# Cross-attention with image tokens: three reorderings on TensorE's in-order queue

### Which function is being tuned?

```python
q = heads(x @ W_q); k_t = heads(text @ W_k); v_t = heads(text @ W_v)      # 32 batches, S 256, C 320, 20 heads
probs_t  = softmax(q k_t^T * scale)                                       # 116 text tokens
text_out = probs_t v_t
qsem = l2norm(probs_t text);  sem = qsem l2norm(ip)^T                     # 4 image tokens
probs_ip = softmax(q k_ip^T * scale + 0.5 * sem) * spatial_mask
out = (text_out + probs_ip v_ip) @ W_out + b_out + x                      # all in float32
```

### Which lines change?

The turned head outputs of a tile now go into PSUM ahead of the products with the image values, as the start of the accumulation rather than its end. Those of the third tile are moved one piece earlier, beside the transposes of the image probabilities, into the other half of the bank. The maxima are turned by a product with an fp32r identity in place of an fp32 transpose. In slot 1 the products of unit s-7 are moved from the end of the slot to just behind the transposes of the keys.

```diff
+TILE2_AT = S
+        ident_r = sb("ident_r", [P, P], f32r)
-        nm_parts = sb("nm_parts", [P, 2, QB, NM_ROWS])
+        nm_parts = sb("nm_parts", [P, 2, QB, NM_ROWS], f32r)
...
+            def head_outputs(b, m, at):
+                for q in range(QB):
+                    last = mm(sharedP[0:ROWS[m], at + q * P:at + (q + 1) * P],
+                              on[b % 2][:, q, m * P:m * P + ROWS[m]], ident[:], start=m != 1 and q == 0, stop=False,
+                              is_transpose=True, skip_group_check=True)
+                return last
+
+            def add_image_values(par, m, at):
+                for n, (half, p) in enumerate(((0, pipThi), (1, pipThi), (0, pipTlo))):
+                    last = mm(sharedP[0:ROWS[m], at:at + S], vbd[par][:, half, m * P:m * P + ROWS[m]], p[:],
+                              start=False, stop=n == 2, skip_group_check=True)
                 return last
...
                 elif piece == PIP:
                     pe.wait_ge(pip_done, b + 1)
+                    pe.wait_ge(on_done, b + 1)
                     for q in range(QB):
-                        last = tr(sharedP[0:H * N_IP, q * P:(q + 1) * P], pip[par][:, q, :], ident[:])
-                elif piece in (TILE2, TILES01):
-                    if piece == TILE2:
-                        pe.wait_ge(on_done, b + 1)
-                        pe.wait_ge(vbd_ready, b + 1)
-                    tiles = (0, 1) if piece == TILES01 else (2,)
-                    for m in tiles:
-                        for n, (half, p) in enumerate(((0, pipThi), (1, pipThi), (0, pipTlo))):
-                            mm(sharedP[0:ROWS[m], m % 2 * S:m % 2 * S + S],
-                               vbd[par][:, half, m * P:m * P + ROWS[m]], p[:],
-                               start=m == tiles[0] and n == 0, stop=False, skip_group_check=True)
-                    for m in tiles:
-                        for q in range(QB):
-                            at = m % 2 * S + q * P
-                            last = mm(sharedP[0:ROWS[m], at:at + P], on[par][:, q, m * P:m * P + ROWS[m]],
-                                      ident[:], start=False, stop=True, is_transpose=True,
-                                      skip_group_check=True)
+                        tr(sharedP[0:H * N_IP, q * P:(q + 1) * P], pip[par][:, q, :], ident[:])
+                    last = head_outputs(b, 2, TILE2_AT)
+                elif piece == TILE2:
+                    pe.wait_ge(vbd_ready, b + 1)
+                    last = add_image_values(par, 2, TILE2_AT)
+                elif piece == TILES01:
+                    for m in (0, 1):
+                        head_outputs(b, m, m * S)
+                    for m in (0, 1):
+                        last = add_image_values(par, m, m * S)
...
                 for q in range(QB):
-                    last = tr(stP[0:NM_ROWS, q * P:(q + 1) * P], nm_parts[:, g, q, :], ident[:])
+                    last = mm(stP[0:NM_ROWS, q * P:(q + 1) * P], nm_parts[:, g, q, :], ident_r[:],
+                              start=True, stop=True)
                 last.then_inc(nm_mm, 1)
...
+                    if piece == K_TRANSPOSED:
+                        products(*unit(b, s - 7))
                     scores(*unit(b, s + 2))
...
                     else:
                         scores_transposed(*unit(b, s - 6))
-                        products(*unit(b, s - 7))
+                        if piece != K_TRANSPOSED:
+                            products(*unit(b, s - 7))
```

More of the change, by code:

```diff
@@ L635, in bank_piece @@
                 elif piece == TILE2:
-                    copy(oThi[0:ROWS[2], 2, :], sharedP[0:ROWS[2], 0:S])
-                    copy(oTlo[0:ROWS[2], 2, :], sharedP[0:ROWS[2], 0:S]).then_inc(oT_done, 1)
+                    copy(oThi[0:ROWS[2], 2, :], sharedP[0:ROWS[2], TILE2_AT:TILE2_AT + S])
+                    copy(oTlo[0:ROWS[2], 2, :], sharedP[0:ROWS[2], TILE2_AT:TILE2_AT + S]).then_inc(oT_done, 1)
                 elif piece == TILES01:
@@ L775, in ip_diagonal @@
                 dve.wait_ge(consts_in, N_CONSTS)
+                v.tensor_copy(ident_r[:], ident[:])
                 v.tensor_scalar(diag[:, 0, :], ident[:], ipnorm[:], None, ALU.mult).then_inc(ip_diag, 1)
@@ L826, in max_high @@
                 wait(dve, nm_mm, 2 * (b - 1) + g + 1)
-                v.tensor_copy(nm_half(g, 0).bitcast(f32r), nm[:, g]).then_inc(nm_high, 1)
+                v.tensor_copy(nm_half(g, 0), nm[:, g]).then_inc(nm_high, 1)
             def max_low(b, g):
@@ L832, in max_low @@
                 dve.wait_ge(nm_high, 2 * b + g + 1)
-                v.tensor_tensor(nm_half(g, 1).bitcast(f32r), nm[:, g], nm_half(g, 0), ALU.subtract
+                v.tensor_tensor(nm_half(g, 1), nm[:, g], nm_half(g, 0).bitcast(f32), ALU.subtract
                                 ).then_inc(nm_split, 1)
@@ L951, in low_output @@
                     dve.wait_ge(oT_done, 2 * b + 1)
-                    v.tensor_tensor(oThi[ROWS[2]:P, 2, :], sharedP[0:ROWS[2], 0:S],
+                    v.tensor_tensor(oThi[ROWS[2]:P, 2, :], sharedP[0:ROWS[2], TILE2_AT:TILE2_AT + S],
                                     oThi[0:ROWS[2], 2, :].bitcast(f32), ALU.subtract).then_inc(bank_free, 1)
```

### What did one profiled run look like?

One profiled execution on the slowest core, in us unless ns is written; L12 is line 12 of the kernel. 1 busy time (PEld: TensorE's weight loads), 2 busy tenths in 40 slices (PEclk: granted clock), 3 DMA queues, 4 the chain that ended last, 5 costly groups with the idle time before them and its releaser, 6 DMA issues.

```text
span 915.2 us, 24664 instructions
## 1 busy us (share of the span) xinstructions
PE 874.2 (96%) x6634; PEld 842.4 (92%) x6634; DVE 751.8 (82%) x3881; ACT 713.1 (78%) x2637; POOL 525.6 (57%) x642
## 2 busy tenths in 40 slices
PE   4679999999999999999999999999999999999995
PEld 4568899999999999999999999999999999999984
DVE  3747888988888888888888988888888888888983
ACT  3268888888888888888888888888888888888851
POOL 2655665655676656556675555576656556674210
PEclk9769999999999999999999999999999999999996
DMA  7534545444555454444545444545454444544310
GB/s 244 145 92 115 130 131 138 127 136 116 134 142 137 132 142 122 132 126 131 141 133 138 128 131 120 136 137 139 131 143 124 134 122 135 136 107 112 92 53 29
DMA packets 71257, 116.49 MB, mean 127 GB/s; under 512 B 15360, under 2 KB 45520, under 8 KB 71120
## 3 DMA queue, kind: packets, MB, share of 16 engines
q1 hardware_dynamic: 70592, 114.75, 45.8%
q10 hardware_dynamic: 528, 0.17, 0.1%
HBM read 41.79 MB, written 10.81 MB: 57 GB/s over the span
## 4 chain that ended last, share of the span: by engine, by line
PE 90%; DVE 4%; ACT 3%; issue 1%; POOL 1%; DMA 0%; POOLq 0%; DVEq 0%; ACTq 0%
PE yP L528 31%; PE sharedP L396 17%; PE stP L514 9%; PE scoresP L489 8%; PE sharedP L457 4%; PE sharedP L422 4%; PE sharedP L440 4%; PE sharedP L442 3%; PE sharedP L463 2%; PE sharedP L444 2%; PE sharedP L426 2%; PE stP L501 2%; PE sharedP L432 1%; ACT prob L661 1%; PE sharedP L449 1%
## 5 line engine op out<-in xcount | busy, mean ns | idle before, releaser
L528 PE MATMUL yP<-rhs,probT 116*128 116x138 f32 x2560 | 353.8, 281 | 0.0
L661 ACT ACTIVATE prob<-scoresP,nm 128x116 f32<-128x116 f32 x1280 | 350.7, 364 | 0.0
L528 PEld LDWEIGHTS yP<-rhs,probT 116*128 116x128 f32 x2560 | 324.0, 190 | 1.6 <-issue 0.3
L847 DVE SCALAR_TENSOR_TENSOR yp<-yP,prob 128x116 f32<-128x116 f32 x1280 | 276.5, 271 | 13.1 <-PE yP L528 12.7
L814 DVE TENSOR_REDUCE nm<-scoresP 128x4 f32<-128x464 f32 x320 | 202.6, 634 | 43.9 <-PE scoresP L489 43.9
L677 ACT ACTIVATE probT<-stP 116x512 f32<-116x512 f32 x320 | 193.3, 604 | 16.3 <-PE stP L514 16.2
L489 PE MATMUL scoresP<-ks,qs 96*128 96x240 f32 x640 | 137.2, 296 | 7.6 <-ACT prob L661 7.6
L514 PE MATMUL stP<-qs,ks 100*116 100x256 f32 x640 | 138.5, 298 | 0.8 <-ACT probT L677 0.7
L1058 POOL TENSOR_TENSOR clo<-cT,cvhi 128x464 fp32r<-128x464 f32 x32 | 38.1, 1192 | 143.2 <-DVE fsh L913 133.1
L489 PEld LDWEIGHTS scoresP<-ks,qs 96*128 96x128 f32 x640 | 102.8, 193 | 10.7 <-ACT prob L661 6.6
L847 DVE DVE_READ_ACCUMULATOR yp<-yP,prob 128x1 f32 x1280 | 103.3, 81 | 0.0
(11 more groups left out here) (139 smaller groups left out, 1823.4 us busy)
## 6 DMA issues: line engine op xcount, KB each, us to landing
xT<-in_xt SPq DMA_DIRECT2D x32, 384.0 KB, 3.3
qs<-qhi SPq DMA_DIRECT2D x128, 96.0 KB, 2.2
ks<-kdhi SPq DMA_DIRECT2D x128, 90.0 KB, 2.1
xn_both<-in_x SPq DMA_DIRECT2D x32, 320.0 KB, 3.1
out_y<-y_both SPq DMA_DIRECT2D x32, 320.0 KB, 2.6
qs<-qhi SPq DMA_DIRECT2D x128, 64.0 KB, 2.0
cT<-in_ctxt SPq DMA_DIRECT2D x32, 240.0 KB, 3.7
ks<-kdhi SPq DMA_DIRECT2D x128, 60.0 KB, 2.0
```

The source lines that it names most:

```text
L528: last = mm(yP[u % 2][:, q, h * YW:(h + 1) * YW], probT[:, u % 2, h, q * P:(q + 1) * P], rhs[b % 2][:, PAIR_AT[u], h * ZW:h * ZW + YW], st ...
L661: last = nc.scalar.activation(prob[:, u, k, :], sc[:, k, 0:T], ACT.Exp, bias=nm[:, u // HALF, k // 2, k % 2, u % HALF:u % HALF + 1])
L847: last = v.scalar_tensor_tensor(yp[:, 2 * q + h, :], yP[u % 2][:, q, at:at + T], 1.0, prob[:, u, 2 * q + h, :], ALU.mult, ALU.mult, accum_ ...
```

### How long did it take before?

| | before |
|---|---|
| time, median of 3 | 916.84 us (915.86 to 917.12) |
| profiled execution: its time, its span | 917.07 us, 915.2 us |
| TensorE matmul busy | 874.2 us, 96% |
| VectorE, ScalarE, GpSimd busy | 751.8 us (82%), 713.1 us (78%), 525.6 us (57%) |
| chain that ended last, TensorE's share | 90% |
| granted TensorE clock, mean | 0.974 |

### What did the forecast say?

TensorE was taken as the bound, at 90% of the chain. Gains of 0.16 and 0.20 us less up to 0.22 us gave 0.14 to 0.44 us a batch, 4.5 to 14 us over 32; taking 8 gave 909 us, range 900 to 917.

### Did it help?

Run time stayed within half a per cent, up by 0.44%.

| | before | changed |
|---|---|---|
| time, median | 916.98 us (915.86 to 917.71) | 920.95 us (920.23 to 921.88) |
| ratio to before | | 1.0044, 95% interval 1.0033 to 1.0055 |
| span of the profiled execution | 915.2 us | 920.0 us |
| one batch, first to first start, median of 27 | 26.365 us | 26.526 us |

The change is slower by 0.44%, where 909 us was forecast. The last line is worked out from the starts of TensorE's matmuls, from the key projection of one batch to that of the next, over the 27 batches behind the first four. The loss is there in every one of them: 0.161 us times 27 is 4.3 us, and the medians of the whole time are 4.0 us apart.

What follows compares the result with a forecast made beforehand.

Steps and rivals of the forecast that it cites:

- Step 1: On TensorE, each passage from fp32 to fp32r costs about 0.08 us; three fewer a batch, two counted at worst, 0.16 us.
- Step 2: Turning a pair of maxima by fp32r takes near 0.12 us, not 0.22, saving 0.10 us in each of two slots.
- Step 3: Slot 5's transposed scores already wait for the exponential, so moving head outputs into slot 4 costs up to 0.22 us.
- Step 4: Slot 1's moved products need an exponential 0.5 us sooner; ScalarE late by 0.4 us a batch gives near 921 us.

### Why was the prediction wrong?

The prediction set gains of 0.16 to 0.24 us a batch (passages from fp32 to fp32r) and 0.20 us (cheaper maxima) against a cost of at most 0.22 us (the moved head outputs). The two gains are the steps that failed: without the moved tile the whole change took 26.321 us a batch in place of 26.365, a gain of 0.044 us in all. The cost came almost in full, 0.205 us, though by a way that was not foreseen.

The change is slower because the head outputs of the third tile, turned beside the image probabilities, stand in front of that piece's only signal and of the maxima. That part alone took the kernel to 923.14 us, 1.0073 times before (1.0057 to 1.0088); the change without it took 914.98 us, 0.9968 times before (0.9958 to 0.9979). Per batch the part costs nearly the same either way: 0.206 us alone (26.571 less 26.365), 0.205 us within the change (26.526 less 26.321).

**The way of the loss.** ScalarE's copy of the transposed probabilities starts 0.22 us later, VectorE's low part of them follows, and VectorE's queue has that at its head: it waits 1.38 us for it instead of 1.16 us and is then busy without a break, so its subtraction, which frees the bank for tiles 0 and 1, comes 0.22 us later too, and so do these tiles. With one VectorE instruction moved behind work that was already there to do, and nothing else, the changed kernel took 917.96 us in place of 920.95, and a batch 26.397 us in place of 26.526; the same edit did nothing to the kernel before (917.59 against 917.38 us). So 0.13 of the 0.205 us a batch lie on VectorE's queue (in whole times 3.0 of some 6.4 us, which is less, near a half). The other 0.08 us, by the timelines, go through ScalarE's copy of the maxima: counted from the transposes of the probabilities it starts 0.985 us later with the moved tile and 0.834 us later without, and in every run the transposed scores of the next slot start 1.92 to 1.93 us behind it. Why the copy is late has two causes that fit alike and were not told apart: in ScalarE's queue it stands behind the copy of the probabilities, which is late with the signal, and the maxima themselves stand behind the head outputs on TensorE.

**Step 1, a passage from fp32 to fp32r costs 0.08 us, and three fewer give 0.16 to 0.24 us: false.** A pair of scores does take 0.08 us more from start to start behind fp32 work. But with the products of slot 1 moved alone, one passage less a batch, the kernel took 916.75 us against 917.06, ratio 0.9999, and the distance over the whole passage stayed 1.86 us: what the output products gave back (0.09 us) the key transposes took (0.07 us), and the rest the rows between. So the 0.08 us is best read as the last part of the fp32 matmul ahead, which shows in the row behind it; on the chain of waits of the kernel before, a pair of scores costs 0.22 to 0.23 us behind either type. For a matmul's record, the Trainium skill, in "Perfetto Trace Analysis", section "Tensor Engine Instruction (MATMUL, LD_WEIGHTS)", says that the start is the start of the operand's prefetch and that the end is computed from the instruction's size and a delay. That is in keeping with the 0.08 us that moved from row to row while the sum stayed at 1.86 us, but no run here shows it.

**Step 2, fp32r maxima save 0.10 us in each of two slots: right for the pair, worth nothing at the end.** The pair took 0.12 us in place of 0.22 us, as worked out. Alone it gave 917.08 us, ratio 1.0005. In slot 9 the transposed scores wait for ScalarE's copy of the maxima, which stands behind two other copies. In slot 4 the eight products behind the cheaper maxima took 0.93 us in place of 0.85 us, so that 0.02 us were left on TensorE; the copy of the maxima did come 0.10 us sooner, but the start of tiles 0 and 1 is held by VectorE, 4.03 us behind the probabilities with or without the cheaper maxima.

**Step 3, slot 5 waits already, so moving the head outputs costs up to 0.22 us in slot 4: the size right, the mechanism half seen.** The wait for the exponential was there (1.27 us between the transposed scores before, 1.23 us after), and the term of 0.22 us was near the 0.205 us measured. But it was set against 0.36 us of gains of which 0.044 us came, and its way was taken to be TensorE's queue alone; the signal of the piece, and who waits for it, was not looked at. That the two sizes agree has a reason all the same: what makes the signal late is the same 0.22 us of head outputs.

**Step 4, the strongest way to the other side, products that wait for a late exponential, 921 us: the right time for a wrong reason.** With the products of slot 1 moved alone nothing was late (916.75 us); that the time ended at 920.95 us is luck.

**What is left of the gain.** Without the moved tile the change is 0.32% faster. From the start of tiles 0 and 1, which VectorE holds at 4.03 to 4.04 us behind the probabilities, it takes 1.42 us to the next transposed scores with the turned outputs first, and 1.48 us in the old order with the cheaper maxima alone; 0.06 us times 31 is near 1.9 us. The new order of tiles 0 and 1 was not run alone, so that it is the cause is argued, not shown.

### What carries over to other kernels?

When work is put into a piece that signals once at its end, price the later signal first: ask who waits for it and what stands behind that in the waiter's queue, even if the engine that does the work seems to be the only bound. A small surplus behind a change of data type is not a price until the same work has been summed over the whole passage, start to start. A saving on the busiest engine counts only where the next instruction there does not wait for another engine's queue.

Putting the signal between the transposes and the head outputs, in the same bank, so that ScalarE would read there while TensorE still writes, was not tried. In the Trainium skill, "PSUM — Partial Sum Buffer", section "PSUM bank collisions raise a hardware error", two engines may not be in the same bank and the same 32 partitions at once; no run here shows it.

### What did the runs show of the hardware?

At a granted clock of 1.00 fp32r kept its rate down to 128 columns: in the changed kernel a pair of such products took 0.12 us and a pair of 240 columns 0.22 to 0.23 us. The eight fp32 products right behind the pair of 128 columns took 0.93 us to the next start, in the kernel with the fp32r maxima alone, where behind the fp32 maxima they took 0.85 us. Three fp32 transposes of 116 columns took 0.23 us to the next start ahead of fp32r work and 0.30 us ahead of fp32 work.
